# Six context lots turned ahead of the first scores, and a folded query weight in the second attention

### What does this kernel compute?

```python
def _L0_xattn_ref(img_feat, comb_feat, Wq, bq, Wk, bk, Wv, bv, gamma, beta):
    q = comb_feat @ Wq + bq
    k = img_feat @ Wk + bk
    v = img_feat @ Wv + bv
    attn = jax.nn.softmax(jnp.einsum('bqd,bkd->bqk', q, k), axis=-1)
    x = jnp.einsum('bqk,bkd->bqd', attn, v)
    ...
def _L1_xattn_ref(ix, iother, W, b):
    ex = jnp.einsum('bld,ed->ble', ix, W) + b
    eother = jnp.einsum('bld,ed->ble', iother, W) + b
    attn = jax.nn.softmax(jnp.einsum('bld,bmd->blm', ex, eother), axis=-1)
    return jnp.einsum('blm,bmd->bld', attn, iother)
...
x = x + _L0_attn_ref(_layernorm(x), ...)
x = x + _L0_xattn_ref(ctx_1024, _layernorm(x), ...)
...
x = x + _L1_xattn_ref(_layernorm(x), ctx_1024, L1_xattn_W, L1_xattn_b)
```

### What was edited?

Lots 0 to 5 are turned before the first scores, the first four into banks 0, 1, 2 and 4; ScalarE copies all lots to CT except lots 6, 8, 10 and 12, which stay with VectorE. Lots 6 to 13 follow at every second step from step 4. The opening's order of work on ScalarE, GpSimd and TensorE is rearranged for this, and six filler matmuls are put ahead of the first scores. For the second attention W^T W, W^T b and b b are formed once in the opening (FOLD2 and three columns of FOLD) and each half's queries come from one product; the constant bias products of the first attention's key bias become an addition on VectorE.

```diff
                 pool.wait_ge(s_ctx_hi, b + 1)
                 pool.tensor_tensor(low, whole, high, ALU.subtract).then_inc(s_ctx_lo, 1)
 
+        KEPT_BY_VECTOR = (6, 8, 10, 12)
+
         def turned_bank(b):
-            return PS[:, 4, :].bitcast(F16).rearrange("p (k q) -> p k q", k=2)
+            return PS[:, b if b < 3 else 4, :].bitcast(F16).rearrange("p (k q) -> p k q", k=2)
+
+        def wait_lots_kept(eng, last):
+            by_vector = len([b for b in KEPT_BY_VECTOR if b <= last])
+            if by_vector:
+                eng.wait_ge(s_ctx_kept, by_vector)
+            eng.wait_ge(s_ctx_kept2, last + 1 - by_vector)
 
         def turn_lots(pe, lots):
             for b in lots:
                 _, parts, rows, cols = lot_of(b)
                 if b == 0:
                     pe.wait_ge(s_idh, 1)
+                    pe.wait_ge(s_lsub, 1)
+                if b == 3:
                     pe.wait_ge(s_lsub, 2)
                 pe.wait_ge(s_ctx_lo, b + 1)
-                if b >= 1:
-                    pe.wait_ge(s_ctx_kept, b)
+                if b >= 4:
+                    wait_lots_kept(pe, b - 1)
                 for k in range(2):
                     for t in range((cols.stop - cols.start + P - 1) // P):
                         src = parts[:, k, t, :] if b < CTX_LOTS - 1 else parts[:, k, :]
                         mm = pe.transpose(turned_bank(b)[:, k, t * P:t * P + rows], src, IDH[0:rows, 0:rows])
                 mm.then_inc(s_ctx_turned, 1)
 
+        def lot_in_bank(b):
+            cols = lot_of(b)[3]
+            return CT[:, :, cols], turned_bank(b)[:, :, 0:cols.stop - cols.start]
+
         def keep_lots(dve, lots):
             for b in lots:
-                cols = lot_of(b)[3]
+                to, turned = lot_in_bank(b)
                 dve.wait_ge(s_ctx_turned, b + 1)
-                dve.tensor_copy(CT[:, :, cols], turned_bank(b)[:, :, 0:cols.stop - cols.start]).then_inc(s_ctx_kept, 1)
+                dve.tensor_copy(to, turned).then_inc(s_ctx_kept, 1)
+
+        def keep_lots_act(act, lots):
+            for b in lots:
+                to, turned = lot_in_bank(b)
+                act.wait_ge(s_ctx_turned, b + 1)
+                act.activation(to, turned, ACT.Copy).then_inc(s_ctx_kept2, 1)
 
         def loads(sp):
             rows = a["x"][0].rearrange("(t p) d -> p t d", p=P)
...
@@ -503,12 +525,10 @@
             pe.wait_ge(s_gk, NORMS.index((3, g)) + 1)
             if g == 0:
                 pe.wait_ge(s_fmc, 1)
-                pe.wait_ge(s_bb, 1)
             pe.matmul(group_in(GROUP_BANKS[g][1], GROUP_TILES[g]), FOLD[:, 0:P], NATW[:, columns_of(GROUP_TILES[g])],
                       start=True, stop=True).then_inc(s_qf, 1)
             for t in GROUP_TILES[g]:
-                pe.matmul(PS[:, b, t:t + 1], NATW[:, t * P:(t + 1) * P], FOLD[:, P + 1:P + 2], start=True, stop=False)
-                mm = pe.matmul(PS[:, b, t:t + 1], ONES[:, :], BIASES[:, :], start=False, stop=True)
+                mm = pe.matmul(PS[:, b, t:t + 1], NATW[:, t * P:(t + 1) * P], FOLD[:, P + 1:P + 2], start=True, stop=True)
             mm.then_inc(s_cb, 1)
 
         def early_high(act, g):
...
@@ -548,13 +568,19 @@
             pe.matmul(PS[:, 1, 0:P], XQT[:, :], W["xwk_t"], start=True, stop=True)
             pe.matmul(PS[:, 1, P:P + 1], W["xwk_t"], C["L0_xattn_bq"], start=True, stop=True)
             pe.matmul(PS[:, 1, P + 1:P + 2], XQT[:, :], C["L0_xattn_bk"], start=True, stop=True)
+            pe.matmul(PS[:, 1, 3 * P:4 * P], W["L1_xattn_W"], W["L1_xattn_W"], start=True, stop=True)
+            pe.matmul(PS[:, 1, P + 3:P + 4], W["L1_xattn_W"], C["L1_xattn_b"], start=True, stop=True)
+            pe.wait_ge(s_bb, 2)
+            pe.matmul(PS[:, 1, P + 2:P + 3], ONES[:, :], BIASES[:, 0:1], start=True, stop=True)
+            pe.matmul(PS[:, 1, P + 4:P + 5], ONES[:, :], BIASES[:, 1:2], start=True, stop=True)
             pe.matmul(PS[:, 1, 2 * P:3 * P], AMT[:, 0, :], W["cos"], start=True, stop=False)
             pe.matmul(PS[:, 1, 2 * P:3 * P], AMT[:, 1, :], W["nsin"], start=False, stop=True).then_inc(s_fm, 1)
 
         def mixing_matrix_kept(act):
             act.wait_ge(s_fm, 1)
-            act.activation(FOLD[:, :], PS[:, 1, 0:P + 2], ACT.Copy).then_inc(s_fmc, 1)
+            act.activation(FOLD[:, :], PS[:, 1, 0:P + 5], ACT.Copy).then_inc(s_fmc, 1)
             act.activation(MIX[:, :], PS[:, 1, 2 * P:3 * P], ACT.Copy, scale=1.0 / P).then_inc(s_fmc, 1)
+            act.activation(FOLD2[:, :], PS[:, 1, 3 * P:4 * P], ACT.Copy).then_inc(s_fmc, 1)
 
         ONES16 = ONES[:, :].bitcast(F16)
 
...
@@ -576,15 +602,17 @@
             for n in range(2, 7):
                 project(pe, n)
             local_scores(pe, 1)
+            local_sums(pe, 0)
             project(pe, 7)
-            local_sums(pe, 0)
+            turn_lots(pe, range(0, 2))
             local_spread(pe, 0)
+            turn_lots(pe, range(2, 3))
             project(pe, 8)
             join(pe, 0)
             local_scores(pe, 2)
             local_sums(pe, 1)
             matrices(pe)
-            turn_lots(pe, range(0, 1))
+            turn_lots(pe, range(3, 4))
             early_turn(pe, 2, 0)
             local_sums(pe, 2)
             local_out(pe, 0)
@@ -592,10 +620,12 @@
             local_turn_back(pe, 0)
             join(pe, 1)
             local_spread(pe, 2)
+            turn_lots(pe, range(4, 5))
             mixing_matrix(pe)
-            turn_lots(pe, range(1, 2))
             early_turn(pe, 3, 0)
+            turn_lots(pe, range(5, 6))
             early_fold(pe, 0)
+            keep_clock(pe, 5, WARM // 8)
 
         def opening_act(act):
             act.wait_ge(s_const, 5)
@@ -606,32 +636,36 @@
             keep_piece(act, 1)
             opening_keep(act, 1)
             act.activation(IDH[:, :], ident, ACT.Copy).then_inc(s_idh, 1)
+            round_lots(act, range(0, 3))
             for n in range(2, 5):
                 keep_piece(act, n)
             local_exp(act, 0)
             keep_piece(act, 5)
             keep_piece(act, 6)
+            round_lots(act, range(3, 6))
+            bias_residual(act, 0)
+            local_repeat(act, 0)
             keep_piece(act, 7)
-            round_lots(act, range(0, 1))
-            local_repeat(act, 0)
-            bias_residual(act, 0)
+            keep_lots_act(act, range(0, 1))
             keep_piece(act, 8)
-            round_lots(act, range(1, 4))
+            keep_lots_act(act, range(1, 3))
             local_exp(act, 1)
-            round_lots(act, range(4, 6))
+            round_lots(act, range(6, 8))
+            keep_lots_act(act, range(3, 4))
             local_exp(act, 2)
             local_repeat(act, 1)
             early_keep(act, 2, 0)
             act.activation(EXPT[:, :], NEGHALF[:, 0:1], ACT.Gelu).then_inc(s_expt, 1)
             local_gelu(act, 0)
+            matrices_kept(act)
             local_repeat(act, 2)
-            matrices_kept(act)
             bias_residual(act, 1)
+            keep_lots_act(act, range(4, 5))
             mixing_matrix_kept(act)
             early_keep(act, 3, 0)
-            round_lots(act, range(6, 8))
+            keep_lots_act(act, range(5, 6))
             early_high(act, 0)
-            round_lots(act, range(8, 9))
+            round_lots(act, range(8, 10))
 
         def opening_dve(dve):
             early_statistics(dve, 1, 0)
...
@@ -680,20 +713,21 @@
             pool.wait_ge(s_const, 5)
             early_rstd(pool, 1, 0)
             early_rstd(pool, 1, 1)
+            rest_lots(pool, range(0, 3))
             local_values(pool, 0)
-            rest_lots(pool, range(0, 2))
+            pool.wait_ge(s_la, 1)
+            rest_lots(pool, range(3, 6))
             early_rstd(pool, 2, 0)
             local_values(pool, 1)
             local_values(pool, 2)
             early_rstd(pool, 3, 0)
-            rest_lots(pool, range(2, 3))
+            rest_lots(pool, range(6, 7))
             early_rstd(pool, 2, 1)
-            rest_lots(pool, range(3, 10))
+            rest_lots(pool, range(7, 10))
             early_rstd(pool, 3, 1)
             rest_lots(pool, range(10, CTX_LOTS))
 
-        TURN_LOT_AT = {2 * b - 4: b for b in range(2, CTX_LOTS - 1)}
...
-        TURN_LOT_AT[22] = CTX_LOTS - 1
+        TURN_LOT_AT = {2 * b - 8: b for b in range(6, CTX_LOTS)}
 
         def opening_queries_pe(pe, t):
             if t in TURN_LOT_AT:
...
@@ -724,8 +758,10 @@
                 pe.wait_ge(s_cbs, EARLY_QUERIES)
 
         def opening_queries_act(act, t):
-            if t < CTX_LOTS - 9:
-                round_lots(act, [9 + t])
+            if t < CTX_LOTS - 10:
+                round_lots(act, [10 + t])
+            if t - 1 in TURN_LOT_AT and TURN_LOT_AT[t - 1] not in KEPT_BY_VECTOR:
+                keep_lots_act(act, [TURN_LOT_AT[t - 1]])
             if t == 1:
                 early_apply_act(act, 2, 1)
...
```

(64 more changed lines are left out.)

### What did one profiled run look like?

How to read it: one execution, slowest core, us unless ns; L and a number is a source line. 1 busy time by engine, 2 the same in 40 slices (tenths; PEclk the granted TensorE clock), 3 DMA queues, 4 the chain that set the end, 5 groups by cost and what they waited for, 6 DMA issues and landing times. The chain is left out here.

```text
span 672.0 us, 14777 instructions
## 1 busy us (share of the span) xinstructions
PE 621.8 (93%) x5711; PEld 468.6 (70%) x5711; DVE 557.8 (83%) x1166; ACT 460.5 (69%) x774; POOL 311.1 (46%) x414
## 2 busy tenths in 40 slices
PE   8898899999998878899999998899999999999993
PEld 6777689999988754333332366799999888777773
DVE  5778789999998758998887358999999993888887
ACT  3565788887877464456667657796878897866661
POOL 1576338575566740322210138197888876010001
PEclk9889999999999989999999999999999999899998
DMA  8200000000008001000000021201010000000001
GB/s 265 86 1 1 1 2 1 1 2 1 2 2 251 2 12 45 10 1 1 1 1 0 1 64 33 63 8 28 31 32 3 1 1 2 1 1 2 1 2 31
DMA packets 11100, 16.82 MB, mean 25 GB/s; under 512 B 1548, under 2 KB 8856, under 8 KB 10776
## 3 DMA queue, kind: packets, MB, share of 16 engines
q1 hardware_dynamic: 10888, 15.89, 7.8%
q10 hardware_dynamic: 144, 0.01, 0.0%
HBM read 10.13 MB, written 0.52 MB: 16 GB/s over the span
## 5 line engine op out<-in xcount | busy, mean ns | idle before, releaser
L1009 ACT ACTIVATE BIG<-BIG,PBIAS 128x512 f32<-128x512 f32 x208 | 143.5, 710 | 37.5 <-DVE BIG L1094 37.1
L1054 DVE TENSOR_TENSOR RM<-PS,RM 128x512 f32<-128x512 f32 x192 | 128.0, 676 | 20.8 <-ACT BIG L1029 17.6
L1029 ACT ACTIVATE BIG<-PS 128x512 f32<-128x512 f32 x208 | 120.0, 581 | 29.9 <-PE PS L944 25.6
L1094 DVE TENSOR_TENSOR BIG<-BIG,PS 128x512 f32<-128x512 f32 x200 | 131.6, 677 | 0.0
L920 POOL TENSOR_TENSOR BIG<-BIG 128x512 f16<-128x512 f32 x96 | 111.6, 1164 | 11.1 <-ACT BIG L1014 4.0
L942 PE MATMUL PS<-QH,CT 128*128 128x256 f16 (+1 forms) x408 | 111.9, 274 | 4.5 <-DVE RM L1051 2.2
L944 PE MATMUL PS<-QH,CT 128*128 128x256 f16 (+1 forms) x408 | 111.9, 274 | 0.0
L943 PE MATMUL PS<-QL,CT 128*128 128x256 f16 (+1 forms) x408 | 111.8, 274 | 0.0
L972 PE MATMUL PS<-VN,BIG 128*128 128x129 f32 x832 | 111.7, 277 | 0.0
L1709 ACT ACTIVATE BIG<-PS 128x1024 f32<-128x1024 f32 (+3 forms) x96 | 73.7, 811 | 48.0 <-PE PS L1649 47.8
L972 PEld LDWEIGHTS PS<-VN,BIG 128*128 128x128 f32 x832 | 101.2, 192 | 1.0
(11 more groups left out here) (384 smaller groups left out, 1262.4 us busy)
## 6 DMA issues: line engine op xcount, KB each, us to landing
BIG<-BIG SPq DMA_DIRECT2D x2, 2048.0 KB, 8.6
VN<-in_ctx SPq DMA_DIRECT2D x1, 1664.0 KB
VN<-in_ctx SPq DMA_DIRECT2D x1, 1536.0 KB, 9.7
BIG<-in_L_ffn_W SPq DMA_DIRECT2D x6, 256.0 KB, 3.1
XN<-in_L_ffn_W SPq DMA_DIRECT2D x6, 256.0 KB, 2.8
BIG<-BIG SPq DMA_DIRECT2D x32, 32.0 KB, 1.8
XT<-in_L_ffn_W SPq DMA_DIRECT2D x4, 256.0 KB, 3.6
SQUARES<-in_squares SPq DMA_DIRECT2D x1, 960.0 KB, 6.0
```

Of the source, the lines that this page charges most:

```text
L1009: act.activation(slot(b), slot(b), ACT.Exp, bias=PBIAS[0:rows_of(chunk(b)[1]), :]).then_inc(s_pr, 1)
L1029: act.activation(slot(b), score_bank(b), ACT.Copy).then_inc(s_scc, 1)
L1054: dve.tensor_tensor(r, score_bank(b), r, ALU.max).then_inc(s_ring, 1)
L1094: dve.tensor_tensor(s2, s2, m.unsqueeze(1).broadcast_to([P, 2, QW]), ALU.subtract).then_inc(s_sub, 1)
```

### How fast was the old version?

| stretch, us | length | PE busy | DVE busy | ACT busy | granted clock |
|---|---|---|---|---|---|
| 24 to 44, local attention | 20.00 | 18.74 | 16.39 | 12.41 | 0.91 |
| 44 to 60, first scores | 16.00 | 15.14 | 10.84 | 9.25 | 0.89 |
| 60 to 80 | 20.00 | 16.97 | 15.58 | 12.82 | 1.00 |
| 80 to 90, first values | 10.00 | 6.80 | 8.82 | 7.79 | 1.00 |
| 380 to 397, queries of the second attention | 17.00 | 16.68 | 6.82 | 10.89 | 1.00 |
| whole span | 672.0 | 621.8 | 557.8 | 460.5 | 0.986 |

### What happened to the run time?

Change in run time: +0.5%.

The changed kernel took 680.97 us (median of 14 runs, 678.13 to 682.55) beside 677.31 us before, also of 14 runs: a ratio of 1.005 with a 95% interval of 1.0032 to 1.0069. The change makes the kernel about 3.7 us slower. The profiled execution has a span of 676.3 us beside 672.0, with the same mean granted clock, 0.986. It is not a typical one: over the 14 timed executions of the changed kernel the mean granted clock runs from 0.976 to 0.986, 0.980 on average, so the profiled execution is the one with the highest clock. In 35 executions of the kernel before, timed later beside the first four experiments, it is 0.985 on average.

The account below looks back on a forecast made before the run. TensorE was taken to bound the stretches touched; 2.5 + 1.0 + 0.6 + 1.8 + 1.9 - 1.0 = 6.8 us, about 7.5 with some relief of VectorE, gave 671.5 us, 8 times in 10 between 666 and 676.5 us.

Parts of the forecast that it names:

- The step that failed: Before the first scores: ScalarE has room for most lot copies; four lots moved there gain from idle time, about 1 us.
- The counter-case: ScalarE's queue held up by late context, some 4 us, later gains lost to VectorE's maxima: about 683 us; slower given 0.04.
- the half-speed stretch in the first scores: Just after the first scores, twelve matmuls at half clock cost 1.28 us; filler and uninterrupted scores save perhaps half, 0.6 us.
- The waits for lots: Between first scores and first value products, TensorE waits 3.5 us for VectorE to empty one bank; about 2.5 us back.
- The bias products: Eight small bias products go, 0.22 us each, saving 1.8 us.
- What is added ahead of the scores: Folded weight and its columns cost about 1 us before the scores; the filler mostly stands in a 0.6 us wait.
- The query products: Second attention: one query product goes in each half, 0.96 us each, 1.9 us, where TensorE runs without a gap.

Follow-up runs that it names:

- the first four experiments: Changed kernel with lot 3's copy moved (674.43 us), VectorE's groups back at step 26 (680.32), both (676.09); kernel before with folded weight alone (676.94 us).

### Why was the prediction wrong?

**The main cause.** The change was forecast at 671.5 us, 7.5 us below the 678.95 known then, and the kernel became slower, by a ratio of 1.005 (1.0032 to 1.0069), because one of the copies handed to ScalarE, that of lot 3, stands in front of the third exponential of the local attention. With that copy alone moved behind the first GELU the kernel took 674.43 us, 0.9957 of the kernel before (0.9934 to 0.998). In the changed kernel's trace the exponential's input was ready at 31.86 us; ScalarE stood idle for 3.37 us until TensorE had turned the lot, copied it from 32.62 us, and began the exponential at 33.55. TensorE waited 1.66 us for it, and then worked at a granted clock of 0.57 from 35 to 43 us.

**The step that failed** is that ScalarE had room for the copies, so that the lots ahead of the scores would gain about 1 us. The only figure on record for this room is ScalarE's busy time, 12.41 of 20 us in the opening before. Instead of the gain the first scores came 4.35 us later, and with the one copy moved 0.2 us earlier than before. (Both are counted from TensorE's first transposes in each trace, since the openings of the profiled executions start up to 1.1 us apart.) An engine that takes its work in order has room only where the entry's inputs are there. The Trainium skill, Perfetto Trace Analysis, section "Tensor Engine Instruction (MATMUL, LD_WEIGHTS)", calls the queues of VectorE, ScalarE and GpSimd strict FIFO; the trace agrees, with a ready exponential 1.69 us behind a copy that waited.

**The counter-case named the right engine and the wrong entry.** It saw ScalarE's in-order queue held up by a late context. The three roundings of context that it feared ran from 13.33 us, directly behind the entry ahead of them, so the context was not late. The entry that held the queue was a copy. That its time, about 683 us, lies near the measured 680.97 is luck: its cause did not occur.

**The clock was counted in the wrong direction.** The forecast took 0.6 us of gain from the half-speed stretch in the first scores. That stretch did go, and so did the one before it in the opening; but a single one of twice the length came in the opening, where TensorE sets the end. With the copy left where it was and 14 filler matmuls in the wait, the clock stayed at 1.00, and the stretch from the last sums of the local attention, which take that exponential, to the first scores fell from 14.43 to 11.51 us, though nothing else was mended; the kernel took 677.02 us, 1.0009 of before (0.9988 to 1.003). With the copy moved the first scores come 4.56 us earlier, counted from the first transposes: 1.66 us is the wait and 2.9 the clock. The price of the clock varies: in another kernel with the same opening and the same wait, where only VectorE's later work was moved, the clock fell for half as long and cost 1.3 us there. The Trainium skill, TensorE: Matmul & The Clock Gate, section "Part 1: The HAM clock gate (the "warmup" mystery)", says that "the default state is throttled, and activity releases the throttle"; the filler run agrees, 1.00 granted against 0.57.

**The waits for lots were mis-sized.** The forecast had 2.5 of the 3.5 us back for which TensorE waits for a lot's copy between the first scores. They went to 2.3 us (1.2 back), no more than the four lots that left the stretch: about 0.29 us for each lot turned there, before and after. From lot 3 on all lots still share one bank, and a ScalarE copy of a lot takes 1.02 us where VectorE's takes 0.68; that this keeps the wait up was not tried. In the same stretch 1.6 us of new waits for ScalarE's normalisation came up, and TensorE's waits together grew from 6.7 to 8.1 us. The stretch from the first scores to the first values did shrink by 2.51 us, from 51.09 to 48.58. The folded weight alone shortens it by 1.34 us, and the half-speed stretch that left it is worth up to 1.7 us (4 us at 0.57), so by these two nothing is left for the lots.

**The bias products were sized right** for the six that stood between the first scores and the first values: 1.34 us measured with the folded weight alone, 6 x 0.22. What is added ahead of the scores was forecast at 1.0 us; there, with two of the small products gone, it moved the first scores by 0.74 us, counted from the first transposes, so the additions by themselves come to about 1.2 us. The first values came 0.60 us earlier, and the kernel took 676.94 us, 0.9987 of before (0.9967 to 1.0006).

**The query products gave half of what was forecast, and lost it again.** Of 2 x 0.96 us the first half's 0.93 arrived at the first scores. The second half's did not, because VectorE's maxima set the pace at the end of that chunk: the products that were spread over steps 22 and 25 now stand at step 22, and VectorE's wait for scores there grew from 0.60 to 1.40 us. The stretch from the first scores of the second attention to the first spread of its maxima over the partitions became 0.88 us longer. With product, high half and low half put back at steps 25 and 26 it fell from 31.98 us, with the copy of lot 3 moved, to 30.35 us, now below the 31.04 of before, and the kernel, with the copy of lot 3 moved as well, took 672.57 us, 0.9934 of before (0.9908 to 0.996). That VectorE's low half at step 24 was to blame by itself is refuted: put back to 26 alone, it left the stretch at 31.89 us.

**What stays open.** Moving the copy is worth 6.3 us by the ratios and 4.7 us by the two profiled spans, or 5.4 counted from the first transposes, 4.6 of it at the first scores. Half-speed stretches at other places (231 to 251 us, 574 to 585 us) differ between the profiled executions of all these kernels; how the rest of the 6.3 us is shared among them was not tried. The granted clocks of the timed executions bear on it. An estimate: the time lost to the clock, the span times one minus its mean granted clock, averages 9.9 us in the kernel before (35 executions), 13.9 in the changed kernel (14) and 7.7 with the copy moved (12). That is 3.9 us more and then 6.2 us less, as much as the times differ, 3.7 and 6.3 us; so nearly the whole loss and its recovery can be clock, part of it outside the opening. That isn't shown, since a stretch at the lower level costs its full price only where TensorE sets the pace. Nor was it tried why the fall behind the same wait is longer in one execution than in another.

### What carries over to other kernels?

Before handing work to an engine with idle time, look at the entry that will stand behind it in its order, and ask when the new entry's own input arrives; a copy that waits for another engine belongs behind everything that is ready earlier. A wait of the matmul engine can cost more than its length when the clock falls behind it: count both, and try filler in a wait that can't be removed. Compare the mean granted clock of all timed executions and not only of the profiled one, and count marks of two traces from an event that both have, not from the start of the span. Where two engines take turns at the limit, work taken from one arrives only where that one is the limit at that step; join two pieces of it at the step where the other engine needs nothing.

### What did the runs show of the hardware?

A single wait of 1.66 us was followed by a stretch at the lower clock level from 35 to 43 us in the changed kernel and from 38 to 42 us in another kernel with the same opening, and with 14 small filler matmuls in the same wait there was none. The length of a wait doesn't decide it alone. A wait of 1.17 us, ending at 27.4 us in the changed kernel, was followed by no fall; one of 1.10 us, ending at 23.6 us in the kernel before, was followed by a fall from 24 to 28 us. Of four kernels with a wait of 2.2 us near 84 us, two had a fall around or behind it (84 to 89 and 86 to 93 us) and two had none. In the eight profiled executions, one of each kernel, the falls before the first values went with the order of the opening: both openings with the old order showed them near 24 to 30 us and 45 to 50 us, both with the copy ahead of the exponential and nothing in the wait showed one between 35 and 43 us, and the four with the copy moved or the wait filled showed none but for the one between 84 and 89 us.
